# A graph network kernel: SyncE's queue instead of ScalarE's issues the stores of a neighbour-sum step

### Which function is being tuned?

```python
def _sage_conv(x, src, dst, W_proj, b_proj, W_l, b_l, W_r):
    n = x.shape[0]
    xp = jax.nn.relu(x @ W_proj + b_proj)
    msg_sum = jax.ops.segment_sum(xp[src], dst, num_segments=n)
    cnt = jax.ops.segment_sum(jnp.ones_like(dst, dtype=x.dtype), dst, num_segments=n)
    aggr = msg_sum / jnp.maximum(cnt, 1.0)[:, None]
    out = aggr @ W_l + b_l + x @ W_r
    norm = jnp.linalg.norm(out, axis=-1, keepdims=True)
    return out / jnp.maximum(norm, EPS)

h = _sage_conv(node_emb, src, dst, W_proj1, b_proj1, W_l1, b_l1, W_r1)
h = jax.nn.relu(h)
out = _sage_conv(h, src, dst, W_proj2, b_proj2, W_l2, b_l2, W_r2)
...
# the whole: x = x + conv(relu(layernorm(x))); x = x + attention(relu(layernorm(x)))
```

### What was edited?

The two or three stores of `y` (and of `x1n` in the second of the two stages) leave ScalarE's program. SyncE's program issues them at the end of its step's body, behind a wait for `y` (`feats`); the loads of the next step's body stand behind them in SyncE's program. The early return of the body without look-ahead becomes a condition, so that the last step stores too.

```diff
--- before.py
+++ after.py
@@ -201,12 +201,9 @@
         dve.wait_ge(S["projected"], done)
         dve.tensor_tensor(y[:, :], py[:, :], b[:, :], ALU.add).then_inc(S["biased"], 1)
 
-    def relu_and_store(act, S, done, msg, rt):
+    def relu(act, S, done):
         act.wait_ge(S["biased"], done)
         act.activation(y[:, 0:D], y[:, 0:D], ACT.Relu).then_inc(S["y"], 1)
-        act.wait_ge(S["y"], done)
-        act.dma_start(msg, y[:, 0:D]).then_inc(S["stored"], 16)
-        act.dma_start(rt, y[:, D:2 * D]).then_inc(S["stored"], 16)
 
 
     S1 = semaphores("first", ["w", "w_late", "ident", "iota", "const", "tri", "zero", "zeroed", "srcs", "dsts", "chain",
@@ -711,16 +708,25 @@
                     load_idx(g, j)
                     sp.wait_ge(S["onehot"][j], R + 1)
                     load_dst(g, j)
-                    if not ahead:
-                        return
-                    rows = window(sp, s + 1)
-                    sp.wait_ge(S["o"], s + 1)
+                    if ahead:
+                        rows = window(sp, s + 1)
+                        sp.wait_ge(S["o"], s + 1)
+                        if last:
+                            sp.wait_ge(S["x1"], s + 1)
+                        load_root(rows, n)
+                        if not last:
+                            wait_here(sp, S4["placed"], sp.snap(s + 2))
+                            load_edges(group_of(sp, s + 3), n)
+                    now = window(sp, s)
                     if last:
-                        sp.wait_ge(S["x1"], s + 1)
-                    load_root(rows, n)
-                    if not last:
-                        wait_here(sp, S4["placed"], sp.snap(s + 2))
-                        load_edges(group_of(sp, s + 3), n)
+                        wait_here(sp, S["feats"], sp.snap(s + 1))
+                        sp.dma_start(msg3[now, :], y[:, 0:D + HEADS]).then_inc(S["stored"], 16)
+                        sp.dma_start(self3[now, :], y[:, D + HEADS:D + 2 * HEADS]).then_inc(S["stored"], 16)
+                        sp.dma_start(x1[now, :], x1n[:, :]).then_inc(S["stored"], 16)
+                    else:
+                        wait_here(sp, S["y"], sp.snap(s + 1))
+                        sp.dma_start(msg2[now, :], y[:, 0:D]).then_inc(S["stored"], 16)
+                        sp.dma_start(root2[now, :], y[:, D:2 * D]).then_inc(S["stored"], 16)
                 rounds = sage_rounds(sp)
                 each_step(sp, rounds, 2, body)
                 if not last:
@@ -905,7 +911,6 @@
                     done = act.snap(s + 1)
                     if not j and not last:
                         copy_sorted(act.snap(s + 3), act.snap(R * 16 + 16))
-                    rows = window(act, s)
                     act.wait_ge(S["mean_transposed"], done)
                     act.copy(aT[:, :, :].rearrange("p c n -> p (c n)"), tpA[:, 0:D]).then_inc(S["meanT"], 1)
                     act.wait_ge(S["o"], done)
@@ -918,15 +923,11 @@
                         act.wait_ge(S["projected"], done)
                         act.wait_ge(S["stored"], done * per_store)
                         act.copy(y[:, 0:D + 2 * HEADS], py[:, 0:D + 2 * HEADS]).then_inc(S["feats"], 1)
-                        act.wait_ge(S["feats"], done)
-                        act.dma_start(msg3[rows, :], y[:, 0:D + HEADS]).then_inc(S["stored"], 16)
-                        act.dma_start(self3[rows, :], y[:, D + HEADS:D + 2 * HEADS]).then_inc(S["stored"], 16)
-                        act.dma_start(x1[rows, :], x1n[:, :]).then_inc(S["stored"], 16)
                     else:
                         act.wait_ge(S["rnorm"], done)
                         act.activation(h[:, :], o[:, :], ACT.Relu, scale=nrm[:, 3:4]).then_inc(S["h"], 1)
                         copy_hT(act, S, done)
-                        relu_and_store(act, S, done, msg2[rows, :], root2[rows, :])
+                        relu(act, S, done)
                 rounds = sage_rounds(act)
                 each_step(act, rounds, 2, body)
                 steps = act.snap(rounds * 2 + 2)
```

### What does the profiler show before the change?

One profiled execution on the slowest core, in us unless ns is written; L12 is line 12 of the kernel. 1 busy time (PEld: TensorE's weight loads), 2 busy tenths in 40 slices (PEclk: granted clock), 3 DMA queues, 4 the chain that ended last, 5 costly groups with the idle time before them and its releaser, 6 DMA issues. The chain is left out here.

```text
span 3831.6 us, 58490 instructions
## 1 busy us (share of the span) xinstructions
PE 2683.4 (70%) x15548; PEld 2044.0 (53%) x15548; DVE 2409.0 (63%) x6649; ACT 1311.9 (34%) x4587; POOL 2600.4 (68%) x2615
## 2 busy tenths in 40 slices
PE   4667676777777774666666766736777777777777
PEld 1235565555555553555555555525666666666665
DVE  3467777777777773333333333327888888888886
ACT  5521111111111111111111111115766767666776
POOL 1037767676767664777777777747777777777773
PEclk9889998989898997888888888867988889999998
DMA  4234444444444443555555555534444344444442
GB/s 130 84 112 121 113 113 117 114 116 113 117 115 115 115 114 85 136 138 138 137 136 138 138 136 138 139 79 109 109 108 110 106 108 106 107 108 107 107 108 55
DMA packets 299193, 439.99 MB, mean 115 GB/s; under 512 B 119906, under 2 KB 217358, under 8 KB 299022
## 3 DMA queue, kind: packets, MB, share of 16 engines
q0 software_dynamic: 126432, 337.34, 33.6%
q1 hardware_dynamic: 125678, 65.89, 6.3%
q10 hardware_dynamic: 47040, 36.27, 2.9%
HBM read 381.81 MB, written 57.44 MB: 115 GB/s over the span
## 5 line engine op out<-in xcount | busy, mean ns | idle before, releaser
L655 POOL DMA_INDIRECT G<-msg,idx x1664 | 1579.6, 949 | 543.1 <-issue 498.4
L943 PE MATMUL bank<-G,OH 128*128 128x257 f32 x3328 | 968.7, 437 | 406.1 <-DMA G<-msg,idx 405.9
L1108 POOL DMA_INDIRECT G<-msg,gidx x882 | 949.7, 1077 | 309.3 <-issue 253.2
L943 PEld LDWEIGHTS bank<-G,OH 128*128 128x128 f32 x3328 | 693.6, 219 | 541.5 <-DMA G<-msg,idx 412.7
L1500 ACT ACTIVATE G<-G,pr 128x64 f32<-128x64 f32 x2744 | 665.3, 341 | 0.0
L1250 DVE TENSOR_REDUCE cmax<-bank 128x4 f32<-128x512 f32 x882 | 600.2, 683 | 35.1 <-PE bank L1577 32.8
L1589 PE MATMUL bank<-G,OH 128*128 128x260 f32 x1764 | 594.1, 451 | 6.5 <-DVE G L1402 3.9
L1577 PE MATMUL bank<-mixedT,sel 108*128 108x128 bf16 x3528 | 373.7, 237 | 107.6 <-DVE cmax L1250 61.8
L1577 PEld LDWEIGHTS bank<-mixedT,sel 108*128 108x128 bf16 x3528 | 283.0, 106 | 249.0 <-DVE cmax L1250 100.7
L873 DVE TENSOR_TENSOR o<-bank,root 128x256 f32<-128x256 f32 x128 | 54.0, 422 | 531.7 <-PE bank L1004 531.7
L1589 PEld LDWEIGHTS bank<-G,OH 128*128 128x128 f32 x1764 | 333.0, 218 | 34.5 <-ACT G L1500 7.8
(11 more groups left out here) (257 smaller groups left out, 3730.6 us busy)
## 6 DMA issues: line engine op xcount, KB each, us to landing
G<-msg,idx POOLq DMA_INDIRECT x1664
root<-root SPq DMA_DIRECT2D x128, 128.0 KB, 2.2
xw<-in_x SPq DMA_DIRECT2D x117, 128.0 KB, 2.1
G<-msg,gidx POOLq DMA_INDIRECT x882
msg<-y ACTq DMA_DIRECT2D x64, 130.0 KB
msg<-y ACTq DMA_DIRECT2D x64, 128.0 KB
root<-y ACTq DMA_DIRECT2D x64, 128.0 KB
x<-x1n ACTq DMA_DIRECT2D x64, 128.0 KB
```

The source lines that it names most:

```text
L655: pool.indirect_dma_start(out=G[:, j, k, 0:D], out_offset=None, in_=msg[0:NODES, :], in_offset=bass.IndirectOffsetOnAxis(ap=idx[:, j, k:k ...
L943: ins = pe.matmul(pagg[j][:, 0:D + 1], OH[:, j, k, :], G[:, j, k, 0:D + 1], start=(k == 0), stop=False)
L1108: pool.indirect_dma_start(out=G[:, j, k, 0:D + HEADS], out_offset=None, in_=msg3[0:NODES, :], in_offset=bass.IndirectOffsetOnAxis(ap=gidx[ ...
```

### How long did it take before?

| what | value |
| --- | --- |
| median time (3 runs, 3841.61 to 3848.17) | 3841.77 us |
| profiled execution, its own time | 3833.4 us |
| span of the profiled execution | 3831.6 us |
| busy over the span: PE, DVE, ACT, POOL | 70%, 63%, 34%, 68% |
| mean granted clock of TensorE | 0.873 |
| first neighbour sums, 300 to 1530 us: granted clock, POOL busy | 0.90, 839.55 us |
| second neighbour sums, 1530 to 2560 us: granted clock, POOL busy | 0.83, 747.12 us |
| load of the root rows, issue to landing (median) | 2.2 us |
| load of the x rows, issue to landing (median) | 2.1 us |

### Did it help?

The kernel now needs 8.0% more time.

| | before | after |
| --- | --- | --- |
| median time (four runs each) | 3844.42 us | 4148.65 us (4140.61 to 4176.88) |
| ratio, 95% interval | | 1.0804, 1.0749 to 1.0859 |
| profiled execution, its own time | 3833.4 us | 4140.61 us |
| span | 3831.6 us | 4138.6 us |
| mean granted clock of TensorE | 0.873 | 0.853 |

The last two rows are the mean distance between the first gathers of one step and the next, from the timelines of POOL, leaving out each stage's start. From first gather to first gather of the following stage the first stage grew from 1230.3 to 1272.6 us (+42). The second grew, from its first gather to its last, from 1044.7 to 1299.4 us (+255). The rest of the span accounts for the other 10 us.

The account below looks back on a forecast made before the run. POOL's gathers were taken to bound both neighbour-sum stages, with later index and destination loads delaying them: 3842 + 140 (second stage) + 25 (first) = about 4007 us. Predicted 4005 us, between 3925 and 4070; slower 0.91.

Parts of the forecast that it names:

- POOL's gathers set the pace and the indices have little slack: Both neighbour-sum stages: POOL issues thirteen gathers a step, 16.2 us, nearly without gaps; in the second, index loads are already close.
- The gather at 2009.02: Second stage: POOL waited for indices in front of this gather, 2.8 us before the previous rows landed.
- The loop of two steps: Second stage: 16 (gathers) + 3 (landing) + 18 = 37 us instead of 32.5; 2.2 us a step, 64 steps, +140 us.
- The load's 2.5 us: Second stage, after y, stores and loop: index load of 2.2 us plus 0.3 us until POOL starts.
- The first stage, forecast at +25 us: Destinations land 3.5 us late for VectorE; most fits in its idle 6 us every second step, leaving 0.4 us a step.
- ScalarE gains nothing: ACT gives up two or three issues of 0.5 us without gain, since it idles two thirds of the span.
- The strongest other side: Rows land soon after POOL's last issue and later loads still arrive in time: 3843 us; within 0.2% given 0.06.
- The 11.6 us that the forecast names: Second stage: time from the sums' start at 2011.84 to the end of y at 2023.47; 13 to 15 us in other steps.

### Why the direction was right and the size was wrong

**The main cause.** SyncE's program holds the loads of the next indices and destinations behind a wait for `y`, the last product of the step's dense chain. With the stores still issued by SyncE but the two loads put ahead of that wait, the kernel took 3841.53 us (ratio to before 0.9992, 0.9982 to 1.0002), against 4148.65 us: all of the loss came back. The loss has two parts of about equal size. With the loads behind the wait but ahead of the stores the kernel took 3993.65 us, and with the wait alone in SyncE's program and the stores left to ScalarE 4014.34 us. So the wait costs some 150 to 170 us, and the stores in front of the loads the other 135 to 155 us.

**That POOL's gathers set the pace and the indices have little slack: right, though the row it was read from does not show it.** In the second of the two neighbour-sum stages POOL's gathers ran nearly without gaps at 16.34 us a step; after the change POOL idled 4 to 5 us for indices in most steps, 20.48 us a step. With the indices' load alone left behind `y`, the kernel took 4082.35 us. The gather at 2009.02, which the forecast took for one that waited for indices, is the last of its group of thirteen, and its gap is the 0.30 us of every gather. The slack stands in another row of the kernel before, the first gather that needs the indices issued at 2019.32:

```profile
2026.53 0.95 POOL L655 DMA_INDIRECT G<-msg,idx  x1 [0.30 <-issue]
```

That is 7.2 us after the issue, 6.0 us in the median step. With 2.0 us to landing and 0.9 us from there to POOL's start (both measured in the kernel in which ScalarE keeps the stores and SyncE only waits) some 3 us of it were slack; this is an estimate.

**The loop of two steps, forecast at 37 us (18.5 a step, +140 us): the step that failed.** The loop was the right one: gathers of one step, landing, dense chain up to `y`, stores, index load, and the gathers of the step two further on. It measured 41.0 us (2 x 20.48), so the second stage grew by 255 us. Its terms, forecast and then measured (medians): 16 and 16.0 us of gathers; 3 and 3.4 us from POOL's last issue to the start of the sums; 18 and 21.4 us from there to POOL's start. The last one splits into 14.6 us to `y` (the 18 us left 13.4 for it; in the steps in which TensorE had waited for rows it was already 14.3 before the change), 2.2 us to the load's issue (2.1 forecast) and 4.6 us from issue to POOL's start (2.5 forecast). 16.0 + 3.4 + 14.6 + 2.2 + 4.6 = 40.8 us.

**The load's 2.5 us was the largest of these errors, 2.1 of 3.8 us.** It was made up of 2.2 us to landing, the median of the root rows' loads before the change, which went out well behind the stores (6 us in one step), and 0.3 us until POOL starts. Measured were 3.7 us to landing and 0.9 us from landing to POOL's gather. Behind the stores of 130, 2 and 128 KB the indices' 6.5 KB landed 3.7 us after issue. Where SyncE waited for `y` and ScalarE's queue issued the stores beside the loads it was 2.0 us, and 1.7 us with the loads issued ahead of the stores. The destinations' load went out 0.7 to 0.8 us behind `y` in both of these kernels, and took 3.4 us beside ScalarE's stores and 1.6 us ahead of the stores. The stores need not be in the same queue: with the stores by SyncE's queue and the loads behind them by ScalarE's it was 3.8 us and the kernel took 4153.12 us. The Trainium skill's page "DMA: Bandwidth & Descriptors", section "Issuing engines are not separate DMA queues", says that transfers issued by different engines run on the same 16 DMA engines and interleave there; by that rule moving the loads to another queue buys nothing, and the runs agree (3.7 and 3.8 us). What in the stores holds the small load up stays open: in the first stage, behind two stores of 128 KB, it landed after 2.5 us, against 1.8 us ahead of them.

**The first stage, forecast at +25 us: right in mechanism, +42 us measured.** VectorE reads the destinations 4.3 us after `y` ends (908.45 to 912.71), and one-hot matrix and sort stand between that and the addition of `o`. This makes a loop from one `y` to the next: its ends at 908.45, 927.04 and 947.15 stand 19.35 us apart on average, where a step took 18.73 us before. The forecast put most of the delay into idle time of every second step; the loop takes it in both. With the destinations' load alone put ahead of the wait, the stage was back at 18.69 us a step.

**The two loops hide each other.** With only the destinations' load held back the kernel took 4063.19 us, with only the indices' 4082.35 us: +221 and +240 us, together more than the +304 us of the change. In the second stage the destinations' loop alone needs 19.1 us a step and the indices' 20.3, so freeing either one leaves most of the loss. (Each time is one run; that the indices' loop is the longer one is read from the us a step.) The forecast saw the destinations' loop for the first stage only.

**That ScalarE gains nothing: right.** It had idled two thirds of the span. With both loads ahead of the wait, handing the stores to SyncE moved nothing outside the interval.

**The strongest other side, loads that still come in time at 3843 us: wrong.** In the second stage the indices had some 3 us to spare before the change. Their load now went out 2.2 us after the end of `y`, where in the step read it had been 4.2 us ahead of it, and reached POOL 4.6 us after its issue instead of the 2.5 us forecast.

### What carries over to other kernels?

A program that issues transfers in order is a chain: before a wait is put into it, list every issue that stands behind the wait and who needs it, and follow each one until it comes back to the wait. If stores must go there, issue the next step's small loads first; if a wait is unavoidable, put the loads ahead of the stores even behind it, and take a load's time from where it will run, with the stores in flight. Where two loads are held, price both loops, since repairing the longer one alone gives back little.

### What did the runs show of the hardware?

A 6.5 KB load issued right behind 260 KB of stores landed after 3.7 us in the second stage, against 1.7 us ahead of them, and another queue did not help (3.8 us). In the first stage it was 2.5 and 1.8 us. Wherever POOL waited for indices, its gather started 0.89 us after they had landed. Issuing stores from SyncE's queue rather than ScalarE's had no cost of its own: 3841.53 against 3842.43 us. TensorE's granted clock in the changed second stage (1560 to 2800 us) was 0.77 where it had been 0.84 before the change (1530 to 2500 us), both means between its two levels of 1.2 and 2.4 GHz, with TensorE's matmuls busy 58% of the time (715.44 of 1240 us) instead of 68% (654.81 of 970 us); the time from the start of the sums to `y`, in the steps in which TensorE had waited for rows, moved from 14.3 to 14.6 us (medians; the means are 14.0 and 14.8 us), once in a loop of 41 us. So the clock looks like a small part of the loss, though no run changed it alone. The 11.6 us that the forecast names are those of a step whose first six sums took 1.57 us after 1.72 us of idle time (at 2011.84); in the changed kernel the six at 2200.08 took 2.94 us after 6.01 us of it.
